# Delta rule: the norm chain of a group inside the solve of the group before, the convolution ahead of the residuals, one context tile within the solve

### Which function is being tuned?

```python
q = silu(conv(x @ Wq + bq, q_conv)).reshape(B, S, h, d)      # B 32, S 64, h 16, d 16
q = q / (norm(q, axis=-1, keepdims=True) + 1e-06)
k = silu(conv(x @ Wk + bk, k_conv)).reshape(B, S, h, d)
k = k / (norm(k, axis=-1, keepdims=True) + 1e-06)
v = silu(conv(x @ Wv + bv, v_conv)).reshape(B, S, h, d)
alpha, beta = sigmoid(x @ Wa + ba), sigmoid(x @ Wb + bb)
out_gate = silu(x @ Wg + bg)
def step(S, t):                                               # scan over time
    Sk = einsum('bhde,bhe->bhd', S, k[t])
    delta = v[t] - alpha[t] * Sk
    S = alpha[t] * S + beta[t] * einsum('bhd,bhe->bhde', delta, k[t])
    return S, einsum('bhde,bhe->bhd', S, q[t])
g = (outs - mean) * rsqrt(var + 1e-5)                         # per batch and head, over time and d
return (out_gate * (g * gn_scale + gn_bias)) @ Wo + bo

# in a later stage; its K and V are the context tiles
k, v = value @ Wk.T + bk, value @ Wv.T + bv
```

### What was edited?

- TensorE: `context(b*4+3)` and `squared(n)` stand between `cross` and `high` of the solve; `norms` stands ahead of `outputs(b,0)`; a new `expand` (the spreading matmuls) between the two `outputs`; `values`, all four `decays` and then `sums(b)` behind them. Three context tiles stay behind the output projection, now tiles 0 to 2 of the group. Only the value half of tile 0 waits for `x_used`.
- ScalarE follows the same order; the parity-masked q is made from the finished SiLU (`masked`) behind the norm chain; `deviation(b)` comes after the decays.
- VectorE: all three pairs of the convolution come ahead of the residuals; `inverse_norms` and `key_norms` go between the scalings of the outputs; `normal(b)` goes behind the grams, ahead of the inversion; `update(b)` comes after 20 steps of the inversion instead of 26.
- `invq` is doubled; the norm chain and the values use other PSUM banks.

```diff
@@ TensorE
+            def expand(n):
+                pe.wait_ge(m["invT_ready"], n + 1)
+                if n:
+                    pe.wait_ge(m["v_kept"], n * GT)
+                for f in range(DC):
+                    nc.tensor.matmul(ps[:, 6 + f, :], consts[64 + 32 * f:96 + 32 * f, C_EXPAND], invT[64 + 32 * f:96 + 32 * f],
+                                     start=True, stop=True).then_inc(m["ex_made"], 1)
...
             def grams(n, t):
-                    pe.wait_ge(m["ex_ready"], n * 4 + 4)
+                    pe.wait_ge(m["vT_ready"], n + 1)
+                    if n:
+                        pe.wait_ge(m["var_ready"], n)
+                        pe.wait_ge(m["o_ready"], n * 4)
...
             def context(i):
...
+                if i >= GT and i % GT == 0:
+                    pe.wait_ge(m["x_used"], i // GT)
...
             for n in range(G + 1):
-                if real(n - 1):
-                    solve(n - 1)
-                if real(n):
-                    squared(n)
-                    pe.wait_ge(m["pad_ready"], n * 6 + 6)
-                    if n >= 2:
-                        pe.wait_ge(m["x_used"], n - 1)
-                    context(n * GT)
-                    if real(n - 1):
-                        sums(n - 1)
-                    decays(n, 0)
+                b = n - 1
+                if real(b):
+                    for k in range(2):
+                        low(b, k)
+                    for k in range(2):
+                        cross(b, k)
+                    context(b * GT + 3)
+                if real(n):
+                    squared(n)
+                if real(b):
+                    for k in range(2):
+                        high(b, k)
+                if real(n):
+                    norms(n)
+                if real(b):
+                    outputs(b, 0)
+                if real(n):
+                    expand(n)
+                if real(b):
+                    outputs(b, 1)
+                if real(n):
                     values(n)
-                    norms(n)
-                    for t in range(1, GT):
+                    for t in range(GT):
                         decays(n, t)
+                if real(b):
+                    sums(b)
+                if real(n):
                     for t in range(GT):
                         grams(n, t)
                     if real(n + 1):
                         project(n + 1)
                         gates(n + 1)
...
-                    if n:
-                        pe.wait_ge(m["x_used"], n)
-                    for i in range(1, GT):
+                    for i in range(GT - 1):
                         context(n * GT + i)
@@ VectorE
                 if real(n):
-                    convolve(n, 0)
+                    for pair in range(3):
+                        convolve(n, pair)
                 if real(b):
                     residual(b, 0)
                     residual(b, 1)
                 if real(n):
-                    convolve(n, 1)
+                    inverse_norms(n)
                 if real(b):
                     outputs(b, 0)
+                if real(n):
+                    key_norms(n)
+                if real(b):
                     outputs(b, 1)
                     totals(b)
-                if real(n):
-                    convolve(n, 2)
-                if real(b):
                     squares(b)
                     statistics(b)
+                if real(n + 1) and real(n):
+                    normalised(n + 1)
                 if real(n):
-                    inverse_norms(n)
+                    for t in range(GT):
+                        gram(n, t)
                 if real(b):
                     normal(b)
                 if real(n):
-                    key_norms(n)
-                    if real(n + 1):
-                        normalised(n + 1)
-                    for t in range(GT):
-                        gram(n, t)
                     dve.wait_ge(gs_in[0], n * 16 + 16)
                     work = invert(nc.vector, step, 0, 0, HB, prod[:, 0])
...
-                        for _ in itertools.islice(work, 14):
+                        for _ in itertools.islice(work, 8):
                             pass
                         if real(b):
                             update(b)
```

More of the change, by code:

```diff
@@ L328, in stage_delta_net @@
         invc = s.sb("invc", [P, GT, 4, 32])
-        invq = s.sb("invq", [P, GT, H])
+        invq = s.sb("invq", [P, 2, GT, H])
         qkm = s.sb("qkm", [P, DC, GB, 4 * S])
@@ L480, in sums @@
                 pe.wait_ge(m["st_ready"], b * 2 + 2)
-                nc.tensor.matmul(ps[:, 1, 0:2 * GT * H], consts[:, C_BATCHSUM], st[:], start=True, stop=True).then_inc(m["st_made"], 1)
+                nc.tensor.matmul(ps[:, 2, 0:2 * GT * H], consts[:, C_BATCHSUM], st[:], start=True, stop=True).then_inc(m["st_made"], 1)
             def output(b):
@@ L508, in squared @@
                 if n:
-                    pe.wait_ge(m["o_ready"], n * 4)
+                    pe.wait_ge(m["k_kept"], n * GT)
                 else:
-                    pe.wait_ge(m["gate_ready"], 1)
+                    pe.wait_ge(m["pad_ready"], 6)
                 for t in range(GT):
                     for k in range(4):
-                        mm = nc.tensor.matmul(ps[:, 0, t * 32 + k * 8:t * 32 + k * 8 + 8], sq[:, k, t * P:(t + 1) * P],
+                        mm = nc.tensor.matmul(ps[:, 4, t * 32 + k * 8:t * 32 + k * 8 + 8], sq[:, k, t * P:(t + 1) * P],
                                               consts[:, C_HEADSUM, 0:P:16], start=True, stop=True)
@@ L534, in values @@
                 pe.wait_ge(m["silu_ready"], n * 6 + 6)
-                pe.wait_ge(m["k_kept"], n * GT + 1)
+                if n:
+                    pe.wait_ge(m["o_ready"], n * 4 - 2)
+                else:
+                    pe.wait_ge(m["gate_ready"], 1)
                 for t in range(GT):
                     for f in range(DC):
-                        mm = nc.tensor.transpose(ps[:, 4 + t // 2, (t % 2) * D + f * P:(t % 2) * D + (f + 1) * P],
+                        mm = nc.tensor.transpose(ps[:, t // 2, (t % 2) * D + f * P:(t % 2) * D + (f + 1) * P],
                                                  act3[:, 4 + f, t * P:(t + 1) * P], ident)
@@ L543, in decays @@
                 pe.wait_ge(m["lr_ready"], n + 1)
[L544 to L547, removed]
+                if t < 2:
+                    pe.wait_ge(m["ex_ready"], n * 4 + 2 + 2 * t)
                 if t >= 2:
@@ L636, in context @@
                 mm.then_inc(m["v_made"], 1)
[L638 to L646, removed]
             project(0)
@@ L670, in _ @@
                         gates(n + 1)
[L671 to L674, removed]
+                if real(b):
+                    output(b)
                 if real(n):
@@ L710, in rounded @@
                     act.wait_ge(m["conv_ready"], n * 6 + k + 1)
[L711 to L714, removed]
                     nc.scalar.activation(act3[:, k], act3[:, k], ACT.Silu).then_inc(m["silu_ready"], 1)
@@ L719, in rounded, with masked @@
                         nc.scalar.activation(sq[:, k], act3[:, k], ACT.Square).then_inc(m["sq_ready"], 1)
+            def masked(n):
+                for k in range(DC):
+                    act.wait_ge(m["silu_ready"], n * 6 + k + 1)
+                    for e in range(2):
+                        nc.scalar.activation(qkm[:, k, :, e * S:(e + 1) * S], act3[:, k].rearrange("p (b s) -> p b s", b=GB), ACT.Identity,
+                                             scale=consts[:, C_PARITY, PAR + e:PAR + e + 1]).then_inc(m["qm_ready"], 1)
             def squares(b):
@@ L754, in norms, with turned, expand, masked_keys @@
                 act.wait_ge(m["ss_made"], n + 1)
[L755 to L762, removed]
+                nc.scalar.activation(invc[:, :, :, 0:8], ps[:, 4, 0:P], ACT.Sqrt).then_inc(m["norm_ready"], 1)
+            def turned(n):
                 act.wait_ge(m["invT_made"], n + 1)
-                nc.scalar.copy(invT[S:P], ps[S:P, 2, :]).then_inc(m["invT_ready"], 1)
-                decays(n, 0)
+                nc.scalar.copy(invT[S:P], ps[S:P, 5, :]).then_inc(m["invT_ready"], 1)
+            def expand(n):
                 for f in range(DC):
                     act.wait_ge(m["ex_made"], n * 4 + f + 1)
-                    nc.scalar.copy(inv[:, f], ps[:, f, :]).then_inc(m["ex_ready"], 1)
+                    nc.scalar.copy(inv[:, f], ps[:, 6 + f, :]).then_inc(m["ex_ready"], 1)
                 for f in range(DC):
                     act.wait_ge(m["ex_made"], n * 4 + 3 + f)
-                    nc.scalar.copy(kn[:, f], ps[:, 2 + f, :]).then_inc(m["ex_ready"], 1)
+                    nc.scalar.copy(kn[:, f], ps[:, 4 + f, :]).then_inc(m["ex_ready"], 1)
+            def masked_keys(n):
                 for f in range(DC):
@@ L777, in norms, with values @@
                                              scale=consts[:, C_PARITY, PAR + e:PAR + e + 1]).then_inc(m["km_ready"], 1)
```

(54 more changed lines are left out.)

7 lines of the change are left out of this document (2 added, 5 removed).

### Where does the old version spend its time?

The page is one execution under the profiler, slowest core; times in us unless marked ns, Lnnn a source line. Parts: engine busy times, 40 slices in busy tenths (PEclk is TensorE's granted clock), DMA queues, the critical chain, the costliest instruction groups (busy, mean ns, idle before and its releaser), DMA issues. The chain is left out here.

```text
span 2221.9 us, 35092 instructions
## 1 busy us (share of the span) xinstructions
PE 1579.4 (71%) x12895; PEld 1093.0 (49%) x12899; DVE 1109.3 (50%) x2407; ACT 636.6 (29%) x1282; POOL 473.6 (21%) x474
## 2 busy tenths in 40 slices
PE   5678879778565425999973788886699998578008
PEld 3346747447245313656541566664476776433003
DVE  5448574683633263001003577775255456544981
ACT  2243423323211100121201455663122222223531
POOL 0107042070310001131320566662000000000500
PEclk9878687895775555999996899997799999789559
DMA  9222012211210103242411122220400101000001
GB/s 318 96 56 98 30 39 87 63 62 41 55 68 1 41 0 133 57 113 61 110 22 58 43 68 60 60 65 15 138 20 22 35 19 39 1 1 0 0 0 38
DMA packets 125896, 124.00 MB, mean 56 GB/s; under 512 B 46426, under 2 KB 107107, under 8 KB 124772
## 3 DMA queue, kind: packets, MB, share of 16 engines
q1 hardware_dynamic: 99236, 90.09, 13.6%
q10 hardware_dynamic: 20416, 24.12, 3.2%
q0 software_dynamic: 6144, 8.39, 2.1%
HBM read 82.73 MB, written 31.46 MB: 51 GB/s over the span
## 5 line engine op out<-in xcount | busy, mean ns | idle before, releaser
L2336 POOL TENSOR_SCALAR ff_u<-ff_u 128x2048 f32<-128x2048 f32 x6 | 34.5, 5748 | 562.0 <-ACT ff_u L2309 562.0
L1700 ACT ACTIVATE ca_prob<-ca_lg,ca_nmx 128x256 f32<-128x256 f32 x256 | 126.9, 496 | 60.1 <-DVE ca_nmx L1792 57.9
L1631 PE MATMUL ca_ps<-ca_kT,ca_qm 128*128 128x256 f32 x512 | 124.4, 398 | 25.0 <-DVE ca_nmx L1792 20.8
L1734 POOL TENSOR_TENSOR ca_prob<-ca_prob,ca_rinv 128x1024 f32<-128x1024 f32 x64 | 119.8, 1893 | 97.9 <-DVE ca_rinv L1774 97.9
L1631 PEld LDWEIGHTS ca_ps<-ca_kT,ca_qm 128*128 128x128 f32 x512 | 98.6, 198 | 47.3 <-DVE ca_nmx L1792 22.0
L1444 PE MATMUL ex_ps_y<-ex_w,ex_hT 128*128 128x256 f32 x512 | 120.1, 388 | 0.9 <-ACT ex_hT L1470 0.9
L1433 PE MATMUL ex_ps_h<-ex_xiT,ex_w 128*128 128x512 f32 x256 | 114.4, 606 | 6.0 <-DMA ex_b<-in_L_ffn_b_dram 6.0
L626 PE MATMUL dn_ps<-dn_ctxT,dn_wk 128*128 128x512 f32 x128 | 73.3, 726 | 59.5 <-issue 55.5
L1784 DVE CUSTOM_DVE_ANT_0 ca_lg<-ca_ps,ca_amb 128x256 f32<-128x256 f32 x256 | 93.0, 420 | 33.2 <-ACT ca_prob L1700 25.2
L1444 PEld LDWEIGHTS ex_ps_y<-ex_w,ex_hT 128*128 128x128 f32 x512 | 96.0, 192 | 21.7 <-issue 9.6
L1411 POOL DMA_INDIRECT moe_out_scr<-ex_yg,moe_idx_tab x32 | 50.4, 1575 | 209.7 <-DVE ex_yg L1491 202.4
(11 more groups left out here) (341 smaller groups left out, 3606.7 us busy)
## 6 DMA issues: line engine op xcount, KB each, us to landing
ex_w<-in_L_ffn_W_dram SPq DMA_DIRECT2D x16, 1024.0 KB
xa_ctxT<-in_ctxT_dram SPq DMA_DIRECT2D x32, 256.0 KB, 5.1
xa_ctxN<-in_ctx_dram SPq DMA_DIRECT2D x16, 512.0 KB, 6.7
kT_scr<-dn_kT ACTq DMA_DIRECT2D x16, 512.0 KB, 4.1
v_scr<-dn_v ACTq DMA_DIRECT2D x16, 512.0 KB, 4.7
ca_kT<-kT_scr SPq DMA_DIRECT2D x32, 256.0 KB, 2.7
ca_v<-v_scr SPq DMA_DIRECT2D x32, 256.0 KB, 2.7
sa_vs<-sa_v SPq DMA_DIRECT2D x16, 512.0 KB, 5.3
```

The lines of the kernel that those rows point to most:

```text
L1631: mm = nc.tensor.matmul(ps[:, 2 * f + r // 2, (r % 2) * S2:(r % 2 + 1) * S2], qm[:, p, f, 2 * r:2 * r + 2], kT[:, p, f, :], start=True, st ...
L1700: ins = nc.scalar.activation(prob[:, p, r], lg[:, p, r], ACT.Exp, bias=nmx[:, p, r:r + 1], accum_out=sums[:, p, r:r + 1])
L1734: nc.gpsimd.tensor_tensor(half, half, rinv[:, p, f * 4:f * 4 + 4].unsqueeze(2).to_broadcast([P, 4, S2]), ALU.mult).then_inc(m["prob_ready" ...
```

### What were the times without the change?

| | before |
|---|---|
| time, median of 3 (us) | 2230.62 |
| the profiled execution, its own time (us) | 2223.69 |
| its span (us) | 2221.9 |
| mean granted TensorE clock, share of full speed | 0.821 |
| TensorE matmul busy (us, share) | 1579.4 (71%) |
| VectorE busy (us, share) | 1109.3 (50%) |
| ScalarE busy (us, share) | 636.6 (29%) |
| GpSimd busy (us, share) | 473.6 (21%) |

### What did the forecast say?

The delta rule stage was taken as a chain, TensorE carrying the solve, VectorE and GpSimd the inversion. 2 x 9 + 3 x 4 + 5 - 3 - 3, about 29 us off, settled at 31: 2199.5 us, 2183 to 2217.

### Faster or slower?

The kernel now needs 2.3% less time.

The changed kernel takes 2180.07 us (median of 4 runs, 2175.62 to 2183.3) against 2230.35 us before (median of 4), a ratio of 0.9766 with a 95% interval of 0.9741 to 0.9792: 50.3 us less. The profiled execution took 2180.41 us with a span of 2178.6 us, 43.3 us less than the span before. The profiled execution before was some 7 us quicker than the median of its kernel, so the traces show less of the gain than the medians do.

The account below looks back on a forecast made before the run.

Parts of the forecast that it names:

- The main mechanism: Passes 2 and 3: earlier update of x lets TensorE reach the solve near the transposes, 8 to 10 us in each.
- the term for the way from the solve to the grams: Passes 1 to 3: TensorE's removed waits, less new waits of the grams, net 4 us each.
- The clock brings 2 us in all: Decays and context tile: sparse small matmuls keep the clock low, or a little better; about 29 us off became 31.
- The context tile isn't removed, only moved: TensorE: the context tile of 9.3 us is only put into the solve; the same holds for the norm chain.
- Pass 0 gains 5 us: Pass 0 loses its context tile ahead of the grams, perhaps 5 us.
- The output normalisation ahead of the inversion costs 1 us a pass: VectorE: some 7 us precede the inversion, mostly hidden behind 3.23 us DMA and 4.92 us GpSimd waits; 1 us a pass.
- The last group gives back 3 us: Last group: the output normalisation costs 3 us where VectorE inverts part of both slots.

### Why was the prediction wrong?

The change brought 50.3 us by the medians (2230.35 to 2180.07 us), 43.8 us of it visible in the traces of the delta rule stage (614.53 to 570.69 us); 31 us were forecast. The main mechanism was foreseen and holds; the term for the way from the solve to the grams was half of what came. The main cause is TensorE's earlier entry into the solve, through the update of x six inversion steps sooner and the keys of the first context tile freed from it. With this part alone put into the old kernel the time fell by 30 us (2226.37 to 2196.22 us), and with this part alone taken out of the new one it rose by 30 us (2180.07 to 2210.11 us). The rest of the change is worth 15 to 16 us of the stage, whichever of the two it is measured against.

Point by point, in the microseconds of the stage:

- **TensorE is late for the solve because its context tiles wait for the update of x: right, and nearly right in size.** 8 to 10 us were forecast in each of passes 2 and 3. The entry was 10.4 and 11.4 us behind the second transposition and is now 1.2 and 0.4 us behind it: 20.2 us in all against 18. In the new order, which puts the output normalisation ahead of the inversion, TensorE would have been 14.9 and 14.3 us late without the early update, so there it removes 27.7 us of lateness, and taking it out cost 28.0 us of the stage. Alone in the old order it brought 29.0 us, of which 22.2 are lateness removed; some of the rest is matmuls at a higher granted clock, with no shown tie to the edit.
- **Removed waits less new ones shorten the way from the solve to the grams by a net 4 us a pass: the step that failed.** 12 us were forecast; the way shortened by 8.4, 7.6 and 8.4 us, 24.4 in all. The waits were mis-sized: 17.2 of the 24.4 us are idle time of TensorE (7.3, 10.5 and 9.8 us before; 1.4, 3.4 and 5.6 us after). The three waits that the forecast named, for the scaled output, the context evacuation and the turned norms, were 1.6, 3.4 and 1.4 us, 6.4 us a pass, and all went. A fourth, 1.15 us for the evacuation of a decay in passes 2 and 3, went too and had not been counted. A net of 4 us left 2.4 us for new waits, on the sums, the statistics and the normalised rows; the only one in the trace is 1.03 us, for the statistics. So these waits alone give 5.4, 6.5 and 6.5 us in passes 1 to 3, 18.4 in all; gaps for which the trace names no releaser took 1.2 us of it back. With the norm chain put back behind the solve the kernel took 2201.62 us, 21.6 more, and TensorE was idle for 15.6 us more on this way.
- **The clock brings 2 us in all: not settled, at most 7.** The other 7.2 of the 24.4 us are TensorE's busy time, 2.4, 0.6 and 4.3 us. That much can differ without a change of order: passes 2 and 3 of the kernel before were busy for 63.16 and 65.58 us, and its pass 1 for 65.35 us in one execution and, with nothing but the update early, for 61.15 us in another. The place in the order did change the speed of single groups. Behind the dense context tile the sums of squares of pass 2 run at 2.4 GHz and take 3.63 us, where they followed the sparse output products at 1.2 GHz and took 6.97, and the high products take 5.97 us instead of some 7. That the tile does it is shown: with the tile taken out from ahead of them, or the squares put ahead of the tile, the squares took 7.00 and 6.99 us at a granted clock of 0.50, which is 1.2 GHz. But the norm chain and the values, which used to run at 2.4 GHz behind the tile (0.60, 1.13, 1.05 and 1.04 us in pass 2), now stand among the output products at 1.2 GHz and take 1.11, 2.08, 1.92 and 1.97 us. That gives 3.3 of the 4.4 us back, and the mean clock of this way is 0.69 in pass 2, where it was 0.70.
- **The context tile isn't removed, only moved: right for passes 1 to 3, and no effect of its place is shown.** With the tile outside the solve the kernel took 2179.21 us against 2180.07.
- **Pass 0 gains 5 us: right in kind, 6.6 measured.**
- **The output normalisation ahead of the inversion costs 1 us a pass: right in mechanism, but it costs nothing.** From the grams to the second transposition passes 0 to 2 took 59.15, 58.53 and 59.17 us against 59.81, 58.71 and 58.76. GpSimd's half of the inversion ends last, and VectorE only waits less for it (0.96 us instead of 4.92).
- **The last group gives back 3 us: it gave back 7.8.** 2.6 are the normalisation ahead of VectorE's part of both slots, as forecast. The other 5.2, from the last update to the end of the stage, had been missed. The old order ran the first tile of each group ahead of the grams, which left three tiles behind the last update; the new one leaves the value half of one, two whole tiles, and one more inside the last solve. That is the keys of one tile more behind the last update. That the last one stands inside the solve makes no difference: with it outside, the time from the last update to the end of the stage was 91.9 us, against 91.4.

Timeline of TensorE in the last pass of the changed kernel, with that tile behind the cross products (L606) of the solve:

```profile
613.35 5.23 PE L606 MATMUL dn_ps<-dn_xn,dn_khi 32*32 32x16 f32 x186 [0.22 <-issue]
618.51 5.76 PE L632 MATMUL dn_ps<-dn_ctxT,dn_wk 128*128 128x512 f32 x8
624.11 3.62 PE L642 MATMUL dn_ps<-dn_wv,dn_ctxT 128*128 128x256 f32 x16
```

The errors sum as follows: the forecast had 12.4 us too little on the way to the grams, 2.2 on the entry and 1.6 on pass 0, and counted 3.4 us too much as given back by the normalisation. Against that go the 4.8 us that the last group gave back beyond the forecast, and the 2 us that the forecast had added for the clock. That leaves the 12.8 us between 31 and 43.8. The remaining 6.5 us between 43.8 and 50.3 don't show in the stage: the profiled execution before was 6.7 us quicker than the median of its kernel, and in later runs the kernel before had a median of 2226.3 us. So up to 4 us of the 50.3 may be a matter of when the kernel before was timed. A sum built on one trace carries such a difference with it.

The convolution ahead of the residuals is worth about 7 us by the medians: with the second and third pair behind the residuals the kernel took 2187.28 us. The forecast had no term for it. The way to the grams was then 1.9 to 3.6 us a pass longer, in pass 2 mostly matmuls at a lower granted clock, not a later start. How the order would cause that isn't shown.

### What carries over to other kernels?

When filler work waits for a buffer that another engine frees, ask where in its program that engine frees it, and which part of the filler touches the buffer at all: moving one 1.2 us instruction six steps up and one wait down by half a tile was worth 28 us of the stage. Put a chain of short dependent steps on several engines between the long steps of something else, and price its waits one by one from the trace, the old ones and the new ones. Put sparse matmuls (many small products) right behind dense ones, but count what the groups that lose that place give back: the squares won 3.3 us a pass here and the norm chain and values lost as much. Work out how late an engine will be in the order in which it will stand, not in the old one, and follow filler that is moved to a later place through to the last pass, where nothing covers it.

### What did the runs show of the hardware that had not been expected?

- The order of two groups of matmuls on TensorE, with the same matmuls in both, moved the kernel by 18.6 us (2180.07 to 2198.68 us); about a third of it was busy time of TensorE, the rest idle time. Thirty-two products of 128x8 took 3.63 us at a granted clock of 1.00 and 6.99 to 7.00 us at 0.50.
- In pass 2 of the changed kernel TensorE was busy for 18.60 of 18.60 us, mostly with output products of 64x16, and the granted clock was 0.50 for all of it.
- The granted clock can fall sooner behind the same dense tile: with two pairs of the convolution behind the residuals the squares of pass 2 began 0.6 us later after the transposition and ran at 0.72 on average instead of 1.00; in passes 1 and 3 they had 0.71 and 0.70 instead of 0.84 and 1.00. The runs don't tell what made the difference.
- Programs that share every stage behind the delta rule differ there by up to 11 us: from the end of the delta rule stage on, the profiled executions took 1498.2 us (context tile outside the solve) to 1509.4 us (the kernel before with the early update alone). Stretches of the changed stage are the safer measure here, not whole spans of single executions.
